# Expert results scattered by GpSimd during the experts' block, which moves from behind unit 22 to behind unit 28; the sort's scatters spread over 13 units; one activation-table load behind the block; a new front; weight splits one unit later

**Profile.** The page is one execution under the profiler, slowest core; times in us unless marked ns, Lnnn a source line. Parts: engine busy times, 40 slices in busy tenths (PEclk is TensorE's granted clock), DMA queues, the critical chain, the costliest instruction groups (busy, mean ns, idle before and its releaser), DMA issues. The chain is left out here.

```text
span 620.4 us, 8430 instructions
## 1 busy us (share of the span) xinstructions
PE 539.5 (87%) x3046; PEld 329.9 (53%) x3046; DVE 370.7 (60%) x576; ACT 316.6 (51%) x469; POOL 398.4 (64%) x315
## 2 busy tenths in 40 slices
PE   3978989999999997879598986999999988989771
PEld 2644545555556654446255545888865544444431
DVE  4576888555687864526285556564435567885314
ACT  2544555555665654425254545444446667646462
POOL 3546566666767868888968896000029999999900
PEclk9988999999999999969988987999999999989795
DMA  9900000000000020000000001222101111112200
GB/s 272 138 18 17 18 18 17 18 1 1 1 1 1 1 68 2 0 14 22 26 10 26 22 22 52 67 72 76 53 25 18 18 17 18 17 18 35 51 0 17
DMA packets 32044, 19.98 MB, mean 32 GB/s; under 512 B 2506, under 2 KB 31108, under 8 KB 32004
## 3 DMA queue, kind: packets, MB, share of 16 engines
q1 hardware_dynamic: 26228, 14.71, 9.5%
q0 software_dynamic: 5632, 4.21, 3.9%
q10 hardware_dynamic: 144, 0.52, 0.2%
HBM read 11.08 MB, written 8.36 MB: 31 GB/s over the span
## 5 line engine op out<-in xcount | busy, mean ns | idle before, releaser
L781 DVE TENSOR_REDUCE q_top<-psum 128x2 f32<-128x1024 f32 x128 | 156.6, 1224 | 102.0 <-PE psum L353 100.5
L629 ACT ACTIVATE probs<-psum 128x1024 f32<-128x1024 f32 x128 | 126.9, 1022 | 47.0 <-PE psum L372 43.8
L380 PE MATMUL psum<-probs,v_now 128*64 128x512 f32 x512 | 124.2, 629 | 3.5 <-ACT probs L629 3.5
L992 POOL TENSOR_TENSOR psums<-probs 128x1024 f32<-128x1024 f32 x32 | 75.8, 2368 | 79.9 <-ACT probs L629 79.9
L618 ACT ACTIVATE o_raw<-psum 128x512 f32<-128x512 f32 x32 | 19.1, 598 | 151.1 <-PE psum L380 151.1
L1000 POOL TENSOR_TENSOR psums<-probs 128x1024 f32<-128x1024 f32 x31 | 77.2, 2490 | 0.0
L1003 POOL TENSOR_TENSOR psums<-psums 128x1024 f32<-128x1024 f32 x31 | 73.1, 2358 | 2.4
L380 PEld LDWEIGHTS psum<-probs,v_now 128*64 128x64 f32 x512 | 35.9, 144 | 72.7 <-issue 72.2
L985 POOL TENSOR_TENSOR o_norm<-o_raw,inverse 128x512 f32<-128x512 f32 x32 | 44.9, 1404 | 41.8 <-issue 31.2
L353 PE MATMUL psum<-k_hi,q_hi 64*128 64x512 f32 x256 | 61.3, 473 | 7.9 <-DVE q_top L781 6.6
L408 PE MATMUL psum<-wo_sb,o_norm 128*128 128x128 f32 x256 | 40.8, 309 | 29.3 <-POOL o_norm L985 29.3
(11 more groups left out here) (190 smaller groups left out, 983.7 us busy)
## 6 DMA issues: line engine op xcount, KB each, us to landing
xs_sorted<-psums SPq DMA_DIRECT2D x10, 258.0 KB, 7.6
xs_in<-xs_sorted SPq DMA_DIRECT2D x10, 258.0 KB, 2.9
ys_sorted<-stage SPq DMA_DIRECT2D x39, 64.0 KB, 1.5
rest<-in_L_attn_h_dram SPq DMA_DIRECT2D x4, 256.0 KB, 5.6
stage<-in_L_ffn_gate_w_dram SPq DMA_DIRECT2D x8, 128.0 KB, 2.0
stage<-in_L_ffn_up_w_dram SPq DMA_DIRECT2D x8, 128.0 KB, 2.1
wd<-in_L_ffn_down_w_dram SPq DMA_DIRECT2D x2, 512.0 KB, 4.7
out_dram<-rest SPq DMA_DIRECT2D x4, 256.0 KB, 2.3
```

Of the source, the lines that this page charges most:

```text
L380: mm = pe.matmul(o_psum[DH * h:DH * h + DH, :], v_now[:, kt, at:at + DH], probs[:, par, kt, h, :], start=(kt == 0), stop=(kt == TB - 1))
L629: act.activation(probs[:, u % 2, kt, :, :], psum[:, bank:bank + 2, :], ACT.Exp, scale=SCALE)\
L781: dve.tensor_reduce(tops[:, :, qt], psum[:, mx_bank:mx_bank + 2, :], AX.X, ALU.max).then_inc(top_ready, 1)
L992: pool.tensor_tensor(psums[:, par, :, :], probs[:, par, 0, :, :], probs[:, par, 1, :, :], ALU.add)\
```

**Timings so far.**

- median of 3 runs: 619.71 us (619.33 to 620.91)
- the profiled execution: its time, its span: 622.18 us, 620.4 us
- TensorE busy: 539.5 us, 87%
- VectorE busy: 370.7 us, 60%
- ScalarE busy: 316.6 us, 51%
- GpSimd busy: 398.4 us, 64%
- mean granted TensorE clock: 0.949 of full

**Task.**

```
xn  = layernorm(x)
q,k,v = xn@Wq, xn@Wk, xn@Wv                  # 16 heads of 64
p   = softmax(q @ k.T / 8)                   # 512x512 per head and batch
att = layernorm(xn + (p @ v) @ Wo) * gamma + beta
w   = softmax(xn @ router_w.T); keep the 2 largest of 8, divide by their sum
ffn = sum over the 2 kept experts e of w_e * (silu(xn@gate_e + bg_e) * (xn@up_e + bu_e)) @ down_e + bd_e
out = x + att + ffn
```

**Patch.** Six edits are made together. (1) The experts' block moves behind unit 28, and the 32 scatters are spread over units 16 to 28, two or three a unit. (2) Batch 2 is summed in `acc` too, so only batch 3 overwrites tokens; `centre` and `finish` of batches 0, 1 and 2 go to units 13 and 14, 21 and 22, 29 and 30. (3) A sorted row carries a 130th number, the token's row in a result table `ys` of 2 x 2048 rows (one half for each slot); VectorE copies it to `home` beside the weight, and in the block GpSimd scatters each result tile straight to those rows (`send_y`), with rows of empty slots out of bounds and left out. SP then loads the table plainly (`load_y`, eight times 256 KB) and GpSimd adds it (`sum_y`, eight 128x512 additions in units 29 to 31). The gathers are gone. (4) ScalarE loads the table set with Exp and Ln explicitly behind the block. (5) At the start TensorE runs 18 matmuls on constants, the rows of gamma, beta and the router are turned behind the first projection and copied out by ScalarE, and GpSimd's first weight split waits for VectorE's. (6) `split(u - 1)` stands in unit u. Some buffers move, and `stats2` and `mv2` are gone.

```diff
...
 GROUPS = 10
-ROW = D + 1
-AFTER = 22
+ROW = D + 2
+AFTER = 28
 EPS = 1e-5
+WARM = 18
...
         def att(b):
-            tiles = slice(TB * b, TB * b + TB)
-            return acc[:, tiles, :] if b < 2 else xn[:, tiles, 0:D]
+            half = slice(TB * (b % 2), TB * (b % 2) + TB)
+            return acc[:, half, :] if b < B - 1 else xn[:, TB * b:TB * b + TB, 0:D]
         def att_tile(t):
-            return acc[:, t, :] if t < 2 * TB else xn[:, t, 0:D]
+            return acc[:, t % (2 * TB), :] if t < (B - 1) * TB else xn[:, t, 0:D]
         def scatter_plan():
-            order = []
-            for before_w, w in (((2, 3), 2), ((0,), 3), ((1,), 0), ((), 1)):
-                for b in before_w:
-                    order += [("s", b, 0, t) for t in range(TB * b, TB * b + TB)]
-                order.append(("w", w, 1, 0))
-                order += [("s", w, 1, t) for t in range(TB * w, TB * w + TB)]
-            per = -(-len(order) // (AFTER - 15))
-            return [order[per * i:per * i + per] for i in range(AFTER - 15)]
-        def gather_plan():
-            order = [(b, slot, t) for pair in ((2, 3), (0, 1)) for slot in range(2) for b in pair
+            order = [(b, slot, t) for b, slot in ((3, 0), (2, 0), (3, 1), (0, 0), (2, 1), (1, 0), (0, 1), (1, 1))
                      for t in range(TB * b, TB * b + TB)]
-            per = -(-len(order) // (LAST - AFTER))
-            return [order[per * i:per * i + per] for i in range(LAST - AFTER)]
+            n = AFTER - 15
+            return [order[len(order) * i // n:len(order) * (i + 1) // n] for i in range(n)]
...
                         down(i - 2, of[i - 2])
-            pe.wait_ge(const_made, 3)
-            turn_rows()
+            pe.wait_ge(const_made, 4)
+            for _ in range(WARM):
+                pe.matmul(psum[:, 2, :], ones_r[:, :], ones_r[:, :].unsqueeze(1).to_broadcast([P, TB, P]),
+                          start=True, stop=True)
             project(0)
+            turn_rows()
                 scores_for_max(0, t)
-                if t == 0:
-                    pe.wait_ge(wv_split, 2)
                     n = 2 * t + half
+                    if t == 0:
+                        pe.wait_ge(wv_split, half + 1)
...
                 act.activation(wv_hi[:, cols], wv_in[:, cols], ACT.Copy).then_inc(wv_rounded, 1)
+            def keep_rows():
+                act.wait_ge(rows_turned, 1)
+                act.activation(rw_hi[:, :], psum[:, rows_bank, 64:64 + E], ACT.Copy).then_inc(rows_kept, 1)
+                act.activation(gb[:, :, :].rearrange("p a n -> p (a n)"), psum[:, rows_bank, 128:128 + 2 * D], ACT.Copy)\
+                   .then_inc(rows_kept, 1)
...
                         keep_hidden(i - 1)
+                act.preload_act_table_set("natural_log_exp_and_others")
...
                     base_roots((u - 10) // 8)
-                if u == 28:
-                    for t in range(2 * TB, 3 * TB):
+                if u in (13, 21, 29):
+                    b = (u - 13) // 8
+                    for t in range(TB * b, TB * b + TB):
                         centre(t)
-                if u == 29:
-                    dve.wait_ge(gathered[2][1], 16 * TB)
-                    for t in range(2 * TB, 3 * TB):
+                if u in (14, 22, 30):
+                    b = (u - 14) // 8
+                    if b == 2:
+                        dve.wait_ge(y_summed, 2)
+                    for t in range(TB * b, TB * b + TB):
...
                 dve.wait_ge(xs_loaded[g % 2], 16 * (g // 2) + 16)
-                dve.tensor_copy(wcol[:, 4 * g:4 * g + 4], xs_in[:, g % 2, :, D]).then_inc(wcol_kept, 1)
+                dve.tensor_copy(wcol[:, 4 * g:4 * g + 4], xs_in[:, g % 2, :, D])
+                dve.tensor_copy(home[:, 4 * g:4 * g + 4], xs_in[:, g % 2, :, D + 1]).then_inc(wcol_kept, 1)
...
                 dve.wait_ge(down_ready, i + 1)
-                if i >= 2:
-                    dve.wait_ge(y_stored[i % 2], 16 * (i // 2))
+                if i >= 4:
+                    dve.wait_ge(y_sent[i % 4], 16 * (i // 4))
                     dve.wait_ge(wcol_kept, i // 4 + 1)
-                dve.tensor_scalar(y_out[:, i % 2, :], psum[:, y_bank + i % 2, 0:D], wcol[:, i:i + 1], None, ALU.mult)\
+                dve.tensor_scalar(y_out[:, i % 4, :], psum[:, y_bank + i % 2, 0:D], wcol[:, i:i + 1], None, ALU.mult)\
...
                 pool.tensor_tensor(sel_r[:, :], sel[:, 0, :], sel[:, 1, :], ALU.subtract).then_inc(table_ready, 1)
+            def set_weights(b):
+                g = slice(TB * b, TB * b + TB)
+                pool.wait_ge(scattered[b][0], 16 * TB)
+                pool.tensor_scalar(xn[:, g, D:], slot_cols[:, 1, g, :], 0.0, None, ALU.add).then_inc(weight_put, 1)
             def scatter(b, slot, t):
-                if slot == 0 and t == 2 * TB:
+                if slot == 0 and t == 3 * TB:
                 if slot == 1 and t % TB == 0:
-                    pool.wait_ge(weight_put, (b + 2) % B + 1)
+                    set_weights(b)
+                    pool.wait_ge(weight_put, (3, 4, 2, 1)[b])
                                         in_=xn[:, t, :], in_offset=None).then_inc(scattered[b][slot], 16)
-            def set_weights(b):
-                g = slice(TB * b, TB * b + TB)
-                pool.wait_ge(scattered[b][0], 16 * TB)
-                pool.tensor_scalar(xn[:, g, D], weight1[:, g], 0.0, None, ALU.add).then_inc(weight_put, 1)
-            def gather(b, slot, t):
-                if (b, slot, t) == (2, 0, 2 * TB):
-                    for par in range(2):
-                        pool.wait_ge(y_stored[par], 16 * ((TILES + 1 - par) // 2))
-                if slot == 1:
-                    pool.wait_ge(gathered[b][0], 16 * TB)
-                elif b < 2:
-                    pool.wait_ge(out_ready, TB * b + TB)
-                pool.indirect_dma_start(out=rest[:, t, :], out_offset=None, in_=ys[:, :],
-                                        in_offset=bass.IndirectOffsetOnAxis(ap=pos[:, slot, t:t + 1], axis=0),
-                                        compute_op=ALU.add).then_inc(gathered[b][slot], 16)
+            def send_y(i):
+                pool.wait_ge(y_kept, i + 1)
+                if i % 4 == 0:
+                    pool.wait_ge(wcol_kept, i // 4 + 1)
+                pool.indirect_dma_start(out=ys[:, :], out_offset=bass.IndirectOffsetOnAxis(ap=home[:, i:i + 1], axis=0),
+                                        in_=y_out[:, i % 4, :], in_offset=None, bounds_check=2 * T - 1,
+                                        oob_is_err=False).then_inc(y_sent[i % 4], 16)
+            def sum_y(n):
+                b, slot = (n // 2 + 2) % B, n % 2
+                if slot:
+                    pool.wait_ge(y_summed, n)
+                else:
+                    pool.wait_ge(y_loaded[b], 32)
+                    pool.wait_ge(beta_added, B)
+                part = rest[:, TB * b:TB * b + TB, :]
+                pool.tensor_tensor(part, part, y_in[:, slot, TB * b:TB * b + TB, :], ALU.add).then_inc(y_summed, 1)
             def extra(u):
-                if u < E:
-                    split(u)
+                if 1 <= u <= E:
+                    split(u - 1)
...
                 if 16 <= u <= AFTER:
-                    for kind, b, slot, t in scatter_plan()[u - 16]:
-                        if kind == "w":
-                            set_weights(b)
-                        else:
-                            scatter(b, slot, t)
+                    for b, slot, t in scatter_plan()[u - 16]:
+                        scatter(b, slot, t)
                 if u > AFTER:
-                    for b, slot, t in gather_plan()[u - AFTER - 1]:
-                        gather(b, slot, t)
+                    for n in range(3 * (u - AFTER - 1), min(3 * (u - AFTER), 2 * B)):
+                        sum_y(n)
                 pool.wait_ge(xn_ready, NT)
+                pool.wait_ge(out_ready, 2 * TB)
...
             pool.memset(psums[:, 2, :, :], 0.0).then_inc(zeros_made, 1)
+            pool.wait_ge(zeros_made, 1)
+            pool.memset(zeros[:, :, D + 1], float(4 * T)).then_inc(zeros_made, 1)
             pool.tensor_scalar(pick[:, :], pick[:, :], -1.0, None, ALU.mult).then_inc(pick_made, 1)
-            pool.wait_ge(xn_ready, TB)
+            pool.wait_ge(w_split, 2)
...
             for u in range(UNITS):
-                unit(u)
+                if u != AFTER + 1:
+                    earlier(u)
+                first_sums(u)
                 if u == AFTER:
+                    earlier(u + 1)
                     add_beta()
+                    for i in range(TILES):
+                        send_y(i)
...
                   .then_inc(xs_loaded[g % 2], 16)
-            def store_y(i):
-                sp.wait_ge(y_kept, i + 1)
-                sp.dma_start(ys[P * i:P * i + P, :], y_out[:, i % 2, :]).then_inc(y_stored[i % 2], 16)
+            def load_y(b):
+                for slot in range(2):
```

(21 more changed lines are left out.)

**Outcome.** New time over old: 0.9273, so faster.

The changed kernel takes 573.93 us (median of 4 runs, 573.61 to 577.75) against 619.64 us for the kernel before beside it (4 runs, 619.33 to 620.91): a ratio of 0.9273, 95% interval 0.9232 to 0.9314. The forecast was 570.8 us, range 563 to 583. The profiled execution took 574.14 us with a span of 572.4, against a forecast span of 571.5.

The account below looks back on a forecast made before the run. TensorE was taken to bound quiet units (13.13 us each) and the block; other stretches' excess could be won. Terms summed to -48.9 us, from 619.71 to 570.8 us, range 563 to 583.

Parts of the forecast that it names:

- front: Start of the kernel: reordered work and a clock raised by matmuls on constants win 4.5 us; reorderings alone 1.5.
- splits, units 2 to 8: Units 2 to 8: splits one unit later remove TensorE's idle time, half of it in units 2 to 5: -4.1 us.
- units 9 to 22: scatters, with `centre` and `finish`: Units 17 to 22 fall to quiet pace, -18.1 us; moved additions in units 13, 14, 21, 22 cost +1.1.
- gathers and loads, five units: Units 24 to 28, now ahead of the block without gathers or table loads, fall to quiet pace: -11.2 us.
- entry of the block: Block starts 8.0 us behind the mark, not 4.8, through late scatters and VectorE's copies: +3.2 us, between 0 and +5.
- inside the block: 39 sends make 51 us, or 72 at a gather's price, under 73.59; TensorE still bounds it, nothing added.
- exit of the block, units 29 and 30: Exit falls from 15.34 to 13.13 us, -2.2; units 29 and 30 together from 31.79 to 25.1, -6.7.
- unit 31 and the end: Four table loads leave the chain, 5.1 us, and the clock stays up longer: -6.4 us, between -4 and -9.
- The lower bound of 11 us: Units 17 to 22: if GpSimd still delayed each unit somewhat, only VectorE's 11.0 us wait on scatters would go.
- rival 1: VectorE's copies wait for sends in the block, which grows by 20 us: kernel 591 us; 12 in 100 for 580 to 600.
- Rival 4: Sends over 1.89 us make the block GpSimd's; gain gone at 3.14 us each, 626 us at 3.3; 3 in 100.

Follow-up runs that it names:

- the other three edits: Changed kernel with `finish` of batch 2 in unit 31, matmuls at the block's entry and sums one unit later, beside the spaced last five sends: 566.86 us, ratio 0.9138.

**Why the prediction was right, and where it was not.**

The direction, the mechanism and the size were right: the span came out 0.9 us above the forecast. That the sum came so close is luck: the exit of the block with units 29 and 30 gave 4.5 us less than forecast, the splits gave 2.5 more, and the entry cost 1.7 less.

| term | forecast | measured |
|---|---|---|
| front | -4.5 | -4.65 |
| splits, units 2 to 8 | -4.1 | -6.6 |
| units 9 to 22: scatters, with `centre` and `finish` | -17.0 | -17.35 |
| gathers and loads, five units | -11.2 | -10.9 |
| entry of the block | +3.2 | +1.5 |
| inside the block | 0 | +0.5 |
| exit of the block, units 29 and 30 | -8.9 | -4.4 |
| unit 31 and the end | -6.4 | -6.1 |
| sum | -48.9 | -48.0 |

*Front.* Right in size and cause: the clock gives 3 of it and the reordering 1.6. The first maximum is at 14.24, the second 1.96 later, where the forecast had 14 and 2. It did not say that the clock holds only in most executions, eight of ten traced.

*Splits.* I gave half of the idle time of units 2 to 5, and all but 1.2 of its 6.2 us was won; putting the splits back costs 6.7.

*Scatters.* The count of GpSimd's work (12.2 us with three, 16.1 with six) was the right reading. The lower bound of 11 us, that only the wait of `add_share` would go, was no lower bound: with that wait gone and the scatters packed the stretch is still 94.97 us, 1.9 less than before.

*Gathers and loads.* The sum is right, its reason half wrong. I named the wait of 1.98 us for Exp as part of the 11.2; the explicit load alone, put into the kernel before, wins nothing there. The sentence that GpSimd is full was the cause.

*Table loads at the end.* Right, and the whole trace has three loads, as named. The trace agrees with the price of 1.28 us rather than with the 2.66 us a switch of the Trainium skill (ScalarE: Activation LUTs, What ACT_TABLE_LOAD costs): put back into the changed kernel the four loads of the earlier trace rows cost 6.2 us together, and taken out of the kernel before they gave 3.0, where 2.66 each would make 10.6.

*Block.* The last scatter started 11.4 us into unit 28 and the first transposition came 3.71 us behind the mark, as estimated. VectorE's two copies took 0.21 and 0.16 us: they started at 431.23, where one addition of GpSimd ended (431.41) and the next had yet to start (431.49). So the entry cost 1.7 less than forecast; rival 1 did not happen. Rival 4 did not happen either, but its price was wrong: the point from which it decides, 3.14 us a send, was worked out from GpSimd's time alone. With 2.54 us of sends a tile the block already takes 3.24 a tile and the kernel is slower than before.

*Exit, units 29 and 30: the step that failed.* I wrote that unit 30 is GpSimd's, 12.2 us. GpSimd's work was 12.24 us; the unit took 14.95. I had costed `finish` at nothing beyond its own length in this unit, though the earlier trace rows had shown how an addition holds VectorE, because in units 14 and 22 it could hide. There it took 3.33 and 3.66 us and hid; beside three more additions it took 6.21 and did not. It takes both: without the sums, in the kernel with the block behind unit 22, `finish` takes 4.12 us and unit 30 12.79. The Trainium skill (SBUF — State Buffer, Who interferes with whom) says that a VectorE instruction with two inputs in SBUF contends with a GpSimd instruction that reads SBUF. The trace agrees for `finish`: 346 ns alone, 1157 on average beside additions. The rest of unit 29 took 14.63 us, 1.7 above what I gave that unit, and that is the low value, since five other traces have 16.4 to 16.6 us with the same instructions. I had put no pause there; the sends in a row make one, which no row of before showed, and with the last five apart the stretch takes 13.79 us, and 12.94 with the other three edits.

*From span to median.* The profiled execution was 0.8 us above its forecast, 574.14 against 573.3, but the median 3.1. I had taken over the 2.5 us by which the profiled execution of before stood above its median; here the two are 0.2 apart. Runs of one kernel differ by 4 us (573.61 to 577.75 here, at mean clocks of 0.965 and 0.955), so a distance between one execution and the median is chance and should not be carried over.

*Open.* What in a row of indirect DMAs stops the other engines. The runs show that it comes from the fourth or fifth in a row on and is gone when they are 2.3 us apart, but not what is held. At the exit VectorE goes on 1.0 to 1.2 us behind the end of the fifth send, in all nine traces with five plain sends. Nor is it shown why the trace of the kernel before has no such wait. The scatters can make one in that kernel too: with the explicit load alone it has one, 1.06 us behind the end of the sixth scatter of unit 16.

```profile
281.31 0.96 POOL L1131 DMA_INDIRECT xs_sorted<-xn,pos  x1 [0.30 <-issue]
...
283.33 1.23 DVE L782 TENSOR_REDUCE q_top<-psum 128x2 f32<-128x1024 f32 x1 [1.87 <-remote]
```

**What to carry to other kernels.**

When several engines show a wait in the same stretch, add up the work of the fullest one, gaps of issue and all, before any wait gets a price: a wait that ends beside a full engine can be a symptom, and here removing it bought nothing. Work that is free in a quiet unit is not free beside another engine that holds it up; ask of each moved instruction what it will run beside. A stretch in which the clock falls in some executions and not in others can be mistaken for the effect of an edit: look at the granted clock stretch by stretch in several traces before you credit or blame one. Small edits that each drown in this can still add up, so try them together too.

**What the runs showed of the hardware.**

- Late in a row of five to eight indirect DMAs issued by GpSimd, 1.27 us apart, and just behind it, VectorE and ScalarE stood still with no known releaser, though not in every such row: VectorE 3.6 us at the block's exit (3.4 to 4.0 in nine traces), 42.0 us in nine waits with doubled sends, 5.0 us in two with packed scatters; none with 2.3 us between the last five.
- An indirect scatter with a bounds check and dropped rows costs GpSimd 971 ns, no more than one without (1003 ns).
- VectorE's `finish` takes 346 ns alone and 1157 ns on average beside GpSimd's additions; VectorE took its usual 0.69 us inside the issue of a scatter of 0.98 us.
- After 18 matmuls on constants TensorE was at 2.4 GHz. It kept this over at most 0.98 us of idle time ahead of the first transpositions in eight executions. In the two in which that time was 1.59 and 1.89 us it was at 1.2 GHz from the third matmul of the first projection on. The front's instructions on TensorE were the same.
